# First stages around one tile, messages in pairs of units, two sets of mix buffers

**Profiler page.** One profiled execution on the slowest core, in us unless ns is written; L12 is line 12 of the kernel. 1 busy time (PEld: TensorE's weight loads), 2 busy tenths in 40 slices (PEclk: granted clock), 3 DMA queues, 4 the chain that ended last, 5 costly groups with the idle time before them and its releaser, 6 DMA issues.

```text
span 540.8 us, 10142 instructions; the slowest of 8 cores (531.0 to 540.8 us)
## 1 busy us (share of the span) xinstructions
PE 397.4 (73%) x4006; PEld 267.8 (50%) x4006; DVE 205.6 (38%) x706; ACT 331.9 (61%) x352; POOL 83.6 (15%) x180
## 2 busy tenths in 40 slices
PE   0743899799999999999999286868648567524054
PEld 0421667567767767767768253534335235311033
DVE  2322237343334333666495034560022552223622
ACT  2654929859494959799462169786445978304420
POOL 3200011010100101010140322350512111000000
PEclk9977799899999999999999578697788678857555
DMA  5866070611607070430057204366636500110000
GB/s 81 155 138 118 0 156 2 137 21 33 127 1 156 1 155 2 93 65 1 2 132 95 39 1 79 51 125 88 99 61 81 68 2 1 39 29 1 1 0 19
DMA packets 38655, 33.24 MB, mean 61 GB/s; under 512 B 14416, under 2 KB 36304, under 8 KB 37712
## 3 DMA queue, kind: packets, MB, share of 16 engines
q1 hardware_dynamic: 38608, 32.59, 32.7%
HBM read 28.90 MB, written 3.41 MB: 60 GB/s over the span
## 4 chain that ended last, share of the span: by engine, by line
PE 50%; ACT 13%; DMA 12%; SPq 11%; DVE 8%; issue 5%; POOL 0%; DVEq 0%; ACTq 0%; POOLq 0%
PE PS L771 18%; PE PS L757 10%; PE PS L787 5%; ACT L1029 4%; PE PS L811 4%; DMA f_gauss<-in_adj 4%; PE PS L843 4%; DMA u_d<-n_u 3%; SPq L496 3%; PE PS L829 2%; ACT f_h L1056 2%; SPq L502 2%; SPq L526 2%; PE PS L857 2%; DMA hw_d<-b_sq 2%
## 5 line engine op out<-in xcount | busy, mean ns | idle before, releaser
L771 PEld LDWEIGHTS PS<-w_W2T,f_h 128*128 128x128 f32 x1024 | 122.6, 196 | 47.1 <-issue 41.2
L1637 DVE TENSOR_TENSOR f_prod<-PS,f_r 128x512 f32<-128x512 f32 x128 | 87.9, 690 | 126.0 <-PE PS L771 125.9
L771 PE MATMUL PS<-w_W2T,f_h 128*128 128x128 f32 x1024 | 134.4, 286 | 0.0
L1048 ACT ACTIVATE f_h<-PS,c_b 128x1024 f32<-128x1024 f32 x64 | 70.6, 1112 | 47.5 <-PE PS L757 47.3
L1056 ACT ACTIVATE f_h<-PS,c_att_b 128x1024 f32<-128x1024 f32 x64 | 69.1, 1111 | 40.5 <-PE PS L811 38.5
L757 PE MATMUL PS<-f_gauss,W1two 64*128 64x512 f32 x256 | 76.3, 675 | 20.2 <-ACT f_h L1048 20.2
L1029 ACT ACT_TABLE_LOAD x67 | 86.0, 1283 | 1.2
L811 PE MATMUL PS<-f_gauss,a_rows 32*128 32x128 f32 x1024 | 49.1, 342 | 34.1 <-POOL f_gauss L690 17.2
L811 PEld LDWEIGHTS PS<-f_gauss,a_rows 32*128 32x128 f32 x1024 | 42.3, 240 | 59.8 <-issue 51.6
L690 POOL TENSOR_TENSOR f_gauss<-a_by_i,a_by_j 128x256 f32<-128x256 f32 x64 | 38.6, 629 | 103.0 <-PE PS L811 69.5
L829 PE MATMUL PS<-f_h,w2sel 128*32 128x512 f32 x256 | 39.5, 702 | 8.1 <-ACT f_h L1056 8.1
(11 more groups left out here) (252 smaller groups left out, 332.4 us busy)
## 6 DMA issues: line engine op xcount, KB each, us to landing
f_gauss<-in_adj SPq DMA_DIRECT2D x14, 1024.0 KB, 11.8
a_rows<-hw_d SPq DMA_DIRECT2D x128, 64.0 KB
f_gauss<-in_adj SPq DMA_DIRECT2D x8, 256.0 KB, 10.1
hw_d<-b_xc SPq DMA_DIRECT2D x4, 256.0 KB, 3.1
hw_d<-b_sq SPq DMA_DIRECT2D x4, 256.0 KB, 3.9
b_x<-in_x SPq DMA_DIRECT2D x2, 256.0 KB, 9.0
att_d<-a_att SPq DMA_DIRECT2D x2, 256.0 KB, 4.2
out_x<-b_x SPq DMA_DIRECT2D x2, 256.0 KB, 2.3
```

Source lines behind the costliest of these rows:

```text
L771: last = PE.matmul(post(graph)[:, k, :], H[n % H_BUFS][:, graph, k * P:(k + 1) * P], W["W2T"][:], start=True, stop=True)
L1048: A.activation(H[n % H_BUFS][:], pre(n), ACT.Softplus, bias=cols["b1"][:]).then_inc(s_ssp, 1)
L1637: V.tensor_tensor(PR[n % PR_BUFS][:, graph], post(graph), R2[:, tile, graph, :].unsqueeze(1).broadcast_to([P, BLOCKS_A_UNIT, P]), MU).then ...
```

**Old kernel.**

- median of the timed runs: 543.16 us
- profiled execution, its own time: 542.57 us
- its span, slowest core (core 6): 540.8 us
- spans of the eight cores: 531.0 to 540.8 us
- TensorE busy: 397.4 us (73%)
- ScalarE busy: 331.9 us (61%)
- VectorE busy: 205.6 us (38%)
- GpSimd busy: 83.6 us (15%)
- ACT table loads: 86.0 us, 67 of them

**Task.**

```python
# layer 0: a filter for every pair of nodes, from the adjacency value
g  = exp(coeff * (adj[..., None] - offsets) ** 2)         # 64 Gaussians a pair
h  = softplus(g @ W1.T + b1) - ln2
Wf = (h @ W2.T + b2) * adj[..., None] * adj[..., None]
y  = einsum('bjf,bijf->bif', relu(norm(x)) @ Wa.T, Wf)    # messages
x += (softplus(y @ Wd1.T + bd1) - ln2) @ Wd2.T + bd2
# layer 1: hyperbolic attention, a silu MLP on log-maps of all pairs
h     = proj(mobius_add(proj(mobius_matvec(W, relu(norm(x)))), bias))
x_loc = clip(logmap(h_i, h_j))                            # all pairs
att   = sigmoid(silu([x_self, x_loc] @ att_w1.T + att_b1) @ att_w2.T + att_b2)
s     = sum_j(att * x_loc * adj)
x    += silu(logmap0(expmap(mlp([x_self, s]) + x_self, h))) mapped back
# layer 2: x += (D^-1/2 adj D^-1/2 @ relu(norm(x))) @ W + b
# layer 3: x += [h, mean over incoming edges of h @ Ws, + h @ Wr] @ W_upd
```

**Modification.**

- Only tile 0 passes through layer norm, transpose and `Wa` ahead of the stream; tiles 1 to 3 and 4 to 7 follow within it (`STAGES`, `ROUNDS`), through one bank.
- Loads: tile 0 of `x` and `W1` are issued by ScalarE's queue; the adjacency of tile 1 is issued ahead of the loads "bias", "mid", "att" and "hb"; that of later tiles is ranked two units earlier.
- The stream goes in pairs of units: two `filters`, two `messages`, two `sums`. `messages` stand 4.4 positions behind `filters` (3.1 before), `sums` 6.6 (4.3). One more buffer each of `H` and `PR`.
- The squares of tile 1 are ranked behind the sixth softplus; before, behind the third.
- `mix` has its own set of buffers for each group, and `mix(1)`, `last(1)` pass through bank 4, the others through bank 7 as before. `mix(1)` on TensorE waits for the last silu.
- All orders are new: among them `lead(0)` and `pair(0)` later in the stream, `lead(1)` ahead of the first `inputs`, and `last(0)` behind the attention and beside `mix(1)`.

```diff
-G_BUFS, H_BUFS, PR_BUFS = 2, 5, 3
+G_BUFS, H_BUFS, PR_BUFS = 2, 6, 4
-SQUARES_AFTER, GAUSS_AFTER = (2, 4), (3, 5)
+SQUARES_AFTER, GAUSS_AFTER = (2, 6), (4, 8)
+STAGES, ROUNDS = ((0,), (1, 2, 3), (4, 5, 6, 7)), ((0,), (1, 2), (3,), (4, 5), (6, 7))
-Z_BANK, FILL_BANK = 6, 7
+Z_BANK, FILL_BANK, LAST_BANK = 6, 7, 4
-LAGS = {"filters": 0.0, "softplus": 1.0, "messages": 3.1, "product": 3.5, "sums": 4.3, "total": 4.7}
+LAGS = {"filters": 0.0, "softplus": 0.2, "messages": 4.4, "product": 4.4, "sums": 6.6, "total": 6.9}
+FIRST_FILTERS = {4: 6.55, 5: 6.56, 6: 6.75, 7: 6.76}
 ATTENTION_AT = {
-    "inputs": (66.8, 69.58, 74.83, 78.52, 81.3, 87.1, 92.04, 96.98, 101.75, 105.17, 109.05, 112.83, 119.66, 122.39, 125.11,
+    "inputs": (76.47, 79.13, 81.68, 84.8, 90.52, 95.46, 100.47, 105.1, 108.26, 111.92, 115.56, 122.38, 125.03, 127.69,
...
-    "weights": (133.46, 200.34),
+    "weights": (138.06, 197.39),
...
-    ("lead", 0, "pe"): (36.05, 44.05, 45.2, 46.2, 47.05, 48.05),
-    ("pair", 0, "pe"): (53.2, 56.2, 56.65, 57.2, 58.2),
-    ("lead", 1, "pe"): (69.07, 70.58, 72.54, 77.9, 79.7, 82.42),
...
-    ("mix", 0, "pe"): (111.23, 145.06, 146.86, 149.58, 153.57),
-    ("last", 0, "pe"): (183.89, 186.71, 195.16, 197.51, 200.06, 202.61, 205.21),
-    ("mix", 1, "pe"): (207.83, 218.97, 220.49, 222.63, 225.87),
-    ("last", 1, "pe"): (246.84, 248.96, 254.82, 256.35, 258.8, 261.25, 263.85),
+    ("lead", 0, "pe"): (38.45, 40.45, 42.45, 44.45, 46.25, 46.55),
+    ("pair", 0, "pe"): (56.45, 58.05, 58.45, 58.55, 60.05),
+    ("lead", 1, "pe"): (70.28, 71.75, 73.78, 80.09, 83.22, 85.87),
...
+    ("mix", 0, "pe"): (113.97, 167.4, 169.1, 172.27, 176.48),
+    ("mix", 1, "pe"): (195.76, 211.32, 214.04, 216.73, 221.1),
+    ("last", 0, "pe"): (215.25, 218.54, 231.62, 233.29, 239.44, 242.2, 245.12),
+    ("last", 1, "pe"): (251.63, 254.05, 260.46, 262.13, 264.88, 267.64, 270.57),
...
 def at(step, n):
-    return n + LAGS[step] if step in LAGS else ATTENTION_AT[step][n]
+    return n // 2 * 2 + n % 2 * 0.1 + LAGS[step] if step in LAGS else ATTENTION_AT[step][n]
...
+def bank_of(chain, g):
+    return LAST_BANK if chain in ("mix", "last") and g == GROUPS - 1 else FILL_BANK
...
-    aXC, aSQ, aST, aUU, ah, aU = places[:6]
+    MIX_PLACES = [places[:6], places[6:10] + places[14:16]]
...
         load_first_adj(0)
-        SP.dma_start(bX[0][:, 0:SIZES[0]], d["x_in"][:, nodes_of(0), :]).then_inc(d_x[0], 16)
-        load("w1")
         load_first_adj(1)
         load("wa")
         load("as")
+        load("w2")
         load_first_adj(2)
-        load("w2")
-        for g in range(1, GROUPS):
-            SP.dma_start(bX[g][:, 0:SIZES[g]], d["x_in"][:, nodes_of(g), :]).then_inc(d_x[g], 16)
         load_first_adj(3)
+        for g in range(GROUPS):
+            rest = slice(1 if g == 0 else 0, SIZES[g])
+            SP.dma_start(bX[g][:, rest], d["x_in"][:, FIRST[g] + rest.start:FIRST[g] + rest.stop, :]).then_inc(d_x[g], 16)
+        load_adj(1)
         load("bias")
         load("mid")
         load("att")
         load("hb")
-        load_adj(1)
...
-        main = [(at("filters", PARTS * (tile - G_BUFS + 1)), lambda tile=tile: load_adj(tile)) for tile in range(2, TILES)]
+        main = [(PARTS * (tile - G_BUFS + 1) - 2.0, lambda tile=tile: load_adj(tile)) for tile in range(2, TILES)]
...
         def mix(g):
...
             PE.wait_ge(f["uu"], g + 1)
+            if g == GROUPS - 1:
+                PE.wait_ge(s_silu, 2 * SETS)
             turn(num["u"], g, fUU)
...
+        A.dma_start(bX[0][:, 0:1], d["x_in"][:, 0:1, :]).then_inc(d_x_first, 16)
+        for to, src in transfers["w1"]:
+            A.dma_start(to, src).then_inc(d_first["w1"], 16)
+        table("natural_log_exp_and_others")
         A.wait_ge(i_off, 1)
-        squares(0, 0)
-        gauss(0, 0)
-        squares(0, 1)
+        for n in range(2):
+            squares(0, n)
+            gauss(0, n)
         turned(0)
-        gauss(0, 1)
         arrived(A, "w1")
-        softplus(0)
-        neighbours(0, 0)
-        softplus(1)
...
-        main = [(at("softplus", n), lambda n=n: softplus(n)) for n in range(2, UNITS)]
+        main = [(at("softplus", n), lambda n=n: softplus(n)) for n in range(UNITS)]
...
-                main += [(at("softplus", first + SQUARES_AFTER[n] + 0.1), lambda tile=tile, n=n: squares(tile, n)),
-                         (at("softplus", first + GAUSS_AFTER[n] + 0.1), lambda tile=tile, n=n: gauss(tile, n))]
+                main += [(first + (SQUARES_AFTER[n] if tile > 1 or n else 4) + 0.38, lambda tile=tile, n=n: squares(tile, n)),
+                         (first + GAUSS_AFTER[n] + 0.4, lambda tile=tile, n=n: gauss(tile, n))]
```

More of the change, by code:

```diff
@@ L111 @@
 TIMES = {
[8 rows of a table removed]
[L120 to L147, removed]
[8 rows of a table added]
+    ("lead", 0, "act"): (39.29, 41.3, 45.3, 46.987, 47.593, 50.987, 51.593, 55.29),
+    ("pair", 0, "act"): (57.3, 58.775, 59.25, 59.725, 60.25, 61.25),
@@ new lines @@
+    ("lead", 1, "act"): (71.09, 71.83, 81.57, 84.9, 86.49, 90.41, 94.22, 95.35),
+    ("pair", 1, "act"): (100.8, 103.05, 104.99, 108.31, 111.97, 117.03),
+    ("mix", 0, "act"): (116.48, 168.31, 171.61, 175.69, 182.52, 187.47, 190.49, 195.54, 199.11, 204.24),
+    ("mix", 1, "act"): (204.34, 213.37, 215.81, 218.89, 225.44, 227.05, 228.95, 231.51, 233.83, 238.96),
+    ("last", 0, "act"): (211.77, 213.93, 217.29, 224.7, 230.65, 232.62, 235.67, 241.17),
+    ("last", 1, "act"): (248.54, 250.65, 253.38, 258.86, 259.49, 261.46, 263.86, 266.62),
@@ new lines @@
+    ("mix", 0, "dve"): (7.475, 163.74, 179.24, 180.0, 184.23, 187.68, 192.31, 197.14, 201.05, 204.45),
+    ("lead", 0, "dve"): (42.475, 43.167, 43.783, 47.012, 47.475, 47.938, 51.167, 51.783, 55.475),
+    ("pair", 0, "dve"): (56.467, 56.483, 58.92, 59.29, 59.66, 60.03, 60.475, 61.65),
+    ("lead", 1, "dve"): (76.23, 76.97, 79.81, 85.56, 86.95, 88.21, 92.01, 94.43, 97.06),
+    ("pair", 1, "dve"): (99.88, 100.08, 105.77, 108.75, 112.41, 112.86, 117.03, 120.07),
+    ("mix", 1, "dve"): (205.83, 207.66, 224.59, 225.35, 227.79, 228.55, 230.76, 231.85, 235.78, 239.32),
@@ new lines @@
+    ("last", 0, "dve"): (211.21, 213.48, 221.66, 222.86, 230.2, 238.85, 241.61, 243.94, 246.89),
+    ("last", 1, "dve"): (247.95, 250.25, 255.82, 257.01, 259.29, 264.3, 267.06, 269.39, 272.34),
+    ("pair", 0, "gp"): (62.35, 63.65, 64.72, 64.73),
+    ("mix", 0, "gp"): (64.71,),
+    ("mix", 1, "gp"): (103.35,),
+    ("pair", 1, "gp"): (105.77, 115.9, 122.33, 123.06),
+    ("last", 0, "gp"): (214.89,),
+    ("last", 1, "gp"): (251.63,),
+    ("mix", 0, "sp"): (1.0, 147.44, 158.2, 170.68),
+    ("pair", 0, "sp"): (46.01, 66.39, 67.43, 71.61),
@@ L148 @@
+    ("pair", 1, "sp"): (115.44, 123.46, 124.5, 128.68),
+    ("mix", 1, "sp"): (172.76, 199.08, 201.71, 247.03),
+    ("last", 0, "sp"): (249.11,),
+    ("last", 1, "sp"): (273.51,),
 }
 def at(step, n):
-    return n + LAGS[step] if step in LAGS else ATTENTION_AT[step][n]
+    return n // 2 * 2 + n % 2 * 0.1 + LAGS[step] if step in LAGS else ATTENTION_AT[step][n]
 class Order:
@@ L221, in fills @@
                 yield
-                numbers[name, g, fill] = len(numbers)
+                bank = bank_of(name, g)
+                numbers[name, g, fill] = bank, counts.get(bank, 0)
+                counts[bank] = counts.get(bank, 0) + 1
             yield
@@ L371, in f_views @@
     def f_views(g):
-        return (place[:, 0:SIZES[g]] for place in (aXC, aSQ, aST, aUU, ah, aU))
+        return (place[:, 0:SIZES[g]] for place in MIX_PLACES[g % 2])
     def flat(ap):
@@ L401, in before, with line, bank, takes @@
             engine.wait_ge(s, count)
[L403 to L407, removed]
+    def line(n, g, width=P):
+        return PS[:, n[0], 0:SIZES[g] * width]
+    def bank(n, g):
+        return line(n, g).rearrange("p (t d) -> p t d", d=P)
     def free(n):
-        before(PE, s_evac, n)
+        before(PE, s_evac[n[0]], n[1])
     def filled(engine, n):
-        engine.wait_ge(s_fill, n + 1)
+        engine.wait_ge(s_fill[n[0]], n[1] + 1)
     def taken(engine, n):
-        engine.wait_ge(s_evac, n + 1)
-    def takes():
-        return s_evac, 1
+        engine.wait_ge(s_evac[n[0]], n[1] + 1)
+    def takes(n):
+        return s_evac[n[0]], 1
+    def fills(n):
+        return s_fill[n[0]], 1
     def numbers(chain, g):
@@ L426, in quads_of, with quad_bank @@
         return [(n, slice(2 * n, min(2 * n + 2, SIZES[g]))) for n in range((SIZES[g] + 1) // 2)]
-    def quad_bank(two):
-        return PS[:, FILL_BANK, 0:(two.stop - two.start) * 2 * P].rearrange("p (t d) -> p t d", d=2 * P)
+    def quad_bank(n, two):
+        return PS[:, n[0], 0:(two.stop - two.start) * 2 * P].rearrange("p (t d) -> p t d", d=2 * P)
     def quads_through(g):
@@ L743, in gp_program @@
         main = [(-1.0, own_rows)]
-        main += [(at("sums", n - 4) if n >= PARTS else 0.1 * n, lambda n=n: squares(n)) for n in range(UNITS)]
```

(106 more changed lines are left out.)

110 lines of the change are left out of this document (52 added, 58 removed), and 10 rows, old and new, of tables (ATTENTION_AT, TIMES).

**Effect.** Run time went down by 6.8%.

The changed kernel takes 0.9316 of the time before (95% interval 0.927 to 0.9363), 37 us less: 506.2 us against 543.36 us (the kernel before, ten executions). The rows of after are of core 7, the slowest of the other six, span 500.3 us.

What follows compares the result with a forecast made beforehand. The prediction held the kernel bound by TensorE until the messages end, with gains only where it idles, plus pairs: 543 - 13 (start) - 2 (pairs) - 3 (attention entry) - 2 (tail) = 523 us, range 508 to 541 us.

Steps and rivals of the forecast that it cites:

- four terms of the sum: Gains forecast over the whole kernel: start 13 us, paired units 2, entry into the attention 3, tail 2.
- Moving last(0) out of the attention: Tail: last(0) runs beside mix(1); attention shortens by some 10 us, tail lengthens by nearly as much, 2 us gained.
- lead(1) in TensorE's gap: Entry into the attention: lead(1) ahead of the first inputs fills TensorE's gap, 3 us; outer products' late start stays.
- Pairs: Stream of messages: same matmuls, but fewer switches of shape, worth perhaps 2 us.
- Start: 20 to 60 us: TensorE idles 19.6 us; 13 us expected back, transfers of tiles 0 and 1 keep the rest.
- The wait that I named: Start: ScalarE idles 11.85 us for tile 1's late adjacency, making half of TensorE's 19.6 us idle.
- The strongest way to the other side: last(0) and mix(1) block each other, tail grows 20 us instead of 8, start gives 5: 548 us; no separate chance.

**Why the prediction was wrong.**

Forecast were 523 us with a range of 508 to 541; measured are 506.2 us (ratio 0.9316), below the range. The direction was right. Of the four terms of the sum three were too small and one was too large. The step that failed most is the value put on the new orders behind the messages: 3 us for lead(1) (the first chain of tiles 4 to 7) at the entry into the attention and 2 us for moving last(0) (the last chain of tiles 0 to 3) into the tail, 5 us together, where 15.6 us were measured.

- **Main cause.** By the median core 19.9 us were won ahead of the first outer product and 20.6 us in the attention, which fell from 155.9 to 135.3 us; the tail gave 2.2 us back. With the old orders behind the messages put back the attention was 156.2 us and the kernel took 521.8 us. So the order of steps on engines that run in order made the second half. Hardly any work was saved (4006 matmuls as before, 65 table loads instead of 67 by the pages); it left the attention for stretches in which the engines had idle time: in the attention TensorE is busy for 95.7 us instead of 111.0 and idle for 39.8 instead of 44.7, and ScalarE loads its table 14 times instead of 20.
- **Moving last(0) out of the attention: 10 us less there, 8 us more in the tail, 2 us net.** The 10 were right: with last(0) alone moved behind the attention, to stand beside mix(1) and last(1), the attention fell by 9.3 us. The price was not: the tail grew by 1.2 us and the net was 7.9 us. I read the low busy share of the tail but not the order of SyncE in it. Before, the weights of group 1 lay ready at 464.04 us and were stored at 470.57 us, right behind the output of last(0). That wait, 6.5 us or more on every core, fell to 0.03 us with last(0) behind it, which covers most of what the tail was to grow by. That last(0)'s other steps ran in the idle time of the tail fits the small growth, and was not tested by itself.
- **lead(1) in TensorE's gap, "3 us".** With its first steps put back behind the first inputs, the attention was 143.9 us instead of 135.3 and the kernel took 7.7 us more. I priced TensorE's own steps alone, and they are indeed some 3 us of full-clock work (busy time weighted by the granted clock, 83.8 against 80.7 us). What the sum left at nothing is what the pause does to the rest: without these steps in it TensorE idles 7.7 us ahead of the first inputs instead of 1.7 (medians), its granted clock over 20 us, from 2 us ahead of the first outer product on, is 0.71 instead of 0.95 and over the attention 0.81 instead of 0.85, and of the 7.7 us by which it is busy longer in the attention 4.6 us are the same matmuls at the lower clock. Two table loads more on ScalarE, 1.28 us each, were not in the sum either. The chain itself also moves: the transpose of `b_xc` in it comes 14.8 us behind the first outer product instead of 5.9. But TensorE idles 39.8 us in the attention either way, so a longer wait for that chain is not what shows there. How much each of the three carries was not isolated.
- **Pairs, "perhaps 2 us".** With 48 of the 64 units in ones the last message ended 7.6 us later and the kernel took 9.3 us more. Two units take 7.22 us in ones and 6.97 us as a pair: 0.25 us times 32 pairs is 8 us, an estimate for the whole stream that the trace of before alone could not have given. The 2 us rested on no row, since TensorE showed busy throughout. In the pair the filters take 1.92 us instead of 2 x 1.06, the sums 1.01 instead of 2 x 0.57, the messages 4.04 instead of 2 x 1.98. The Trainium skill, page "TensorE: Matmul & The Clock Gate", section "The mechanism", says that a weight load runs beside matmuls in flight only where its row group differs; the filters alternate between two halves of the rows, and by that rule eight of them in a row overlap once more than two times four. The trace agrees in direction for filters, with 0.20 us a pair. Why the sums gain 0.13 us was not isolated.
- **Start, 13 us back of the 19.6 us for which TensorE idled.** Too large. With the load and the squares of tile 1 late again, the last message ended 7.0 us later and the kernel took 3.5 us more (interval 4.6 us on either side). The 19.6 us were read from core 6, where the squares of tile 1 began at 48.46 us; on core 7 the same squares began at 40.33 us and TensorE idled 12.0 us. Between 20 and 60 us core 6 got 10.9 us back (19.6 to 8.7), the median core 6.7 us (15.8 to 9.1), and with that load late again the median core idled 15.7 us. The wait that I named was the right one for this stretch; its size held for the worst cores only. The single stage of tile 0 and the loads on ScalarE's queue were not tried alone.
- **The strongest way to the other side**, last(0) and mix(1) blocking each other with 20 us more tail, did not come: the tail of the changed kernel is 80.1 us, at a granted clock of 0.58 and 0.50 at the end, as before (0.59 and 0.50).

The parts add up only roughly: 15.6 us (all orders behind the messages), 9.3 us (pairs, 48 units) and 3.5 us (tile 1's load) make 28.4 of 37.2 us; 16 more units in pairs, the rest of the start, and intervals of some 4 us on each number stand between the two. That last(0) with 7.9 us and lead(1) with 7.7 us sum to just the 15.6 us is in part luck, within such intervals: of the 20.9 us of attention between the old orders and the new they cover 9.3 + 8.6 us, and 3.0 us are left. Up to the last message, 7.6 and 7.0 of the 19.1 us are covered, and 7.6 x 16/48 = 2.5 us more is an estimate for the other units. Whether the late place of mix(0) (the chain behind group 0's attention) gives anything is open. Moved late while its store stood behind row loads in SyncE's order, the kernel took 4.6 us more, with intervals that just overlap, and TensorE waited 10.6 us at its transpose by the median core instead of 5.8; in the changed kernel it waits 1.0 us or less there.

**What to carry to other kernels.**

With engines that run in order, price a step of a side chain by what stands behind it in every engine's order, the DMA issuing one included, and not by its own duration alone: moving 3 us of TensorE's work into a 10 us wait gave 7.7 us. The clock granted behind the shorter pause was 0.95 instead of 0.71 over 20 us, and the chain behind that work came 9 us sooner. The Trainium skill, page "Perfetto Trace Analysis", section "Sequencer Loop", has an engine's instruction wait in its queue for its semaphores; the trace agrees, with 9.85 us at the first `inputs` while ready sums stood behind it. The place of a store in SyncE's order counts in the same way: once its wait of 6.5 us was gone, the tail took in a whole chain for 1.2 us. Size a gain at the start from all cores and not from the slowest, and test an engine that is busy throughout by start-to-start times: 100% busy hid 0.25 us in each 7.22.

**What the runs showed of the hardware that was not expected.**

- Eight half-height matmuls of the filters in a row take 1.92 us, four take 1.06 us; 32 narrow ones of the sums take 1.01 us, 16 take 0.57 us, all at a granted clock of 1.00. Full-size messages gain nothing from standing together (4.04 against 2 x 1.98 us).
- Running the same program, the eight cores received their 2 MB of adjacency for tile 1 up to 9.8 us apart (first use between 40.33 and 50.10 us, each at the end of a wait for the transfer), though all moved 111 GB/s over the first 60 us. With the transfer issued 10.8 us earlier the first use lay between 35.80 and 39.73 us, at 146 GB/s, and only two cores still waited for it.
- The clock behind the pause ahead of the first `inputs` went with its length. On core 1 of the changed kernel TensorE idled 1.41 us there and was granted 1.00 over the 20 us around; with lead(1)'s steps put back behind, it idled 10.85 us and was granted 0.67. The same two matmuls took 1.10 us at the full level and 2.08 us at the half.
